# Graph network on one core: convolution sums by groups of four units, and four buffers for weighted rows in attention

**Profile.** The page is one execution under the profiler, slowest core; times in us unless marked ns, Lnnn a source line. Parts: engine busy times, 40 slices in busy tenths (PEclk is TensorE's granted clock), DMA queues, the critical chain, the costliest instruction groups (busy, mean ns, idle before and its releaser), DMA issues. The chain is left out here.

```text
span 6817.5 us, 113509 instructions
## 1 busy us (share of the span) xinstructions
PE 4733.9 (69%) x27409; PEld 3561.5 (52%) x27409; DVE 3630.8 (53%) x10995; ACT 2119.6 (31%) x6088; POOL 4810.2 (71%) x4797
## 2 busy tenths in 40 slices
PE   2699999999999995555555555556666666666655
PEld 2466666666666664444444444445455544554543
DVE  5688888888888887333333333333333333333334
ACT  3577777777777776000000000002000000000001
POOL 2777777777777764777777777773777777777775
PEclk7899999999999998555555555555555555555556
DMA  5777777777777766222222222222111111111115
GB/s 178 249 213 215 214 215 214 210 221 213 217 216 215 216 185 202 53 53 53 53 53 53 53 53 53 53 53 55 40 34 34 34 34 35 35 34 35 33 27 164
DMA packets 518284, 778.47 MB, mean 114 GB/s; under 512 B 144324, under 2 KB 394972, under 8 KB 517481
## 3 DMA queue, kind: packets, MB, share of 16 engines
q0 software_dynamic: 176288, 376.45, 21.9%
q1 hardware_dynamic: 303586, 359.85, 16.5%
q10 hardware_dynamic: 37783, 34.96, 1.6%
HBM read 693.70 MB, written 81.14 MB: 114 GB/s over the span
## 5 line engine op out<-in xcount | busy, mean ns | idle before, releaser
L1724 POOL DMA_INDIRECT c_g<-conv_table,c_idx x3128 | 2959.3, 946 | 1075.5 <-issue 951.8
L1803 PE MATMUL c_sums<-c_g,acc 128*128 x7040 | 1968.4, 440 | 1674.4 <-SPq L1687 1587.1
L1803 PEld LDWEIGHTS c_sums<-c_g,acc 128*128 128x128 f32 x7040 | 1625.1, 322 | 2170.7 <-issue 2159.1
L1036 POOL DMA_INDIRECT acc<-gat_table,ga_idx x1564 | 1590.2, 1017 | 639.0 <-issue 448.8
L1767 DVE TENSOR_TENSOR acc<-acc,c_sums 128x128 f32 (+1 forms) x1760 | 446.3, 254 | 2642.2 <-PE c_sums L1803 2426.4
L1415 PE MATMUL ga_sums<-ga_wg,ga_S 128*128 128x265 f32 x3520 | 916.9, 403 | 9.9 <-DVE ga_wg L1288 9.9
L1752 DVE TENSOR_SCALAR acc<-iota_row,c_dcol 128x128 f32<-128x128 f32 x3520 | 813.1, 325 | 1.4 <-issue 0.5
L1365 PE MATMUL ga_dstp<-ga_oht,ga_h 128*128 128x256 bf16 x5280 | 727.2, 274 | 7.2 <-DVE ga_prod L1221 7.2
L1415 PEld LDWEIGHTS ga_sums<-ga_wg,ga_S 128*128 128x128 f32 x3520 | 639.1, 191 | 177.0 <-issue 53.6
L1221 DVE SCALAR_TENSOR_TENSOR ga_prod<-acc,ga_a_dst,ga_dstp 128x512 f32<-128x512 f32 x880 | 623.5, 737 | 103.0 <-ACT acc L1073 96.7
L1908 ACT COPY acc<-t_tp 128x512 f32<-128x512 f32 (+1 forms) x25 | 14.3, 576 | 1988.0 <-PE t_tp L1926 1988.0
(11 more groups left out here) (247 smaller groups left out, 3632.8 us busy)
## 6 DMA issues: line engine op xcount, KB each, us to landing
ga_h<-h_parts SPq DMA_DIRECT2D x880, 192.0 KB
ga_dl<-dl_rows SPq DMA_DIRECT2D x110, 512.0 KB
c_g<-conv_table,c_idx POOLq DMA_INDIRECT x3128, 2.5
acc<-gat_table,ga_idx POOLq DMA_INDIRECT x1564
h_parts<-h_split SPq DMA_DIRECT2D x14, 1344.0 KB
gat_table<-h_out SPq DMA_DIRECT2D x14, 952.0 KB, 6.5
x_rows<-md_x SPq DMA_DIRECT2D x14, 896.0 KB, 7.0
fc_x<-x_rows ACTq DMA_DIRECT2D x98, 128.0 KB, 2.1
```

Source lines behind the costliest of these rows:

```text
L1036: pool.indirect_dma_start(G[:, (v * PC + j) * HROW:(v * PC + j + 1) * HROW], None, gat_table, bass.IndirectOffsetOnAxis(idx[:, c:c + 1], 0 ...
L1724: pool.indirect_dma_start(G[:, c % (2 * SLOTS), :], None, table, bass.IndirectOffsetOnAxis(idx[:, c:c + 1], 0)).then_inc(rows_in[c // 2 % ...
L1803: last = nc.tensor.matmul(sums[:, b % R, 0:width], S[:, u * CH + 2 * b + j, :], flat[:, bass.ds(slots[b] * (2 * width) + j * width, width) ...
```

**Old kernel.**

| what | value |
|---|---|
| median of 3 runs | 6812.67 us (6798.81 to 6825.41) |
| profiled execution, its own time | 6819.45 us |
| span in the profile | 6817.5 us |
| TensorE matmul busy | 4733.9 us (69%) |
| VectorE busy | 3630.8 us (53%) |
| ScalarE busy | 2119.6 us (31%) |
| GpSimd busy | 4810.2 us (71%) |
| TensorE from 1000 to 2000 us (attention) | 953.20 us busy, granted clock 0.99 |
| TensorE from 3200 to 4000 us (first convolution) | 420.57 us busy, granted clock 0.50 |

**Task.**

```python
def attention(h, src, dst, edge_attr):
    h = (h @ W.T).reshape(n, 8, 32)
    enc = relu(edge_attr @ edge_W.T + edge_b)
    alpha = sum(h[src] * a_src) + sum(h[dst] * a_dst) + sum(enc * h[dst])
    attn = segment_softmax(leaky(alpha, 0.2), dst)
    return segment_sum(h[src] * attn, dst) + bias

def gcn_conv(x, src, dst, W, b):
    h = x @ W                       # to 128, then to 64 columns
    return segment_sum(h[src] * norm, dst) + b   # with self loops

x = x + attention(relu(layernorm(x)), src, dst, edge_attr)
h = relu(layernorm(x))
c1 = relu(batch_norm(gcn_conv(h, ...)))
c2 = relu(batch_norm(gcn_conv(c1, ...)))
x = x + relu(concat(h, c1, c2) @ Wfc + bfc)
```

**Change tried.** The convolutions put the sums of four units side by side in one PSUM bank (4 x 128 or 4 x 64 columns). TensorE waits once for the rows, the one-hots and the freed bank of four units, and counts the four as finished together; VectorE waits once for each four. Attention gets four buffers of weighted rows (two before) and three of products (four before), with the waits moved accordingly. Three 128x128 softmax tiles go from tensors of their own into the work area.

```diff
-    QD = 4
+    QD = 3
...
+        t1, t2, ex = (from_work(P) for _ in range(3))
...
-        t1 = sb(ctx, "ga_t1", [P, P])
-        t2 = sb(ctx, "ga_t2", [P, P])
-        ex = sb(ctx, "ga_ex", [P, P])
-        wg = [sb(ctx, f"ga_wg{r}", [P, 2, WROW]) for r in range(2)]
+        wg = [sb(ctx, f"ga_wg{r}", [P, 2, WROW]) for r in range(4)]
...
-                    nc.vector.scalar_tensor_tensor(prod[k % QD], enc[r], ...
+                    nc.vector.scalar_tensor_tensor(prod[n % QD], enc[r], ...
...
-                    dve.wait_ge(sum_done, n + 3)
+                    dve.wait_ge(sum_done, n + 1)
...
-                        last = nc.tensor.matmul(sums[b % 2][:, 0:WROW], S[b % 4][:, j, :], wg[b % 2][:, j, :], start=j == 0, stop=j == 1)
+                        last = nc.tensor.matmul(sums[b % 2][:, 0:WROW], S[b % 4][:, j, :], wg[b % 4][:, j, :], start=j == 0, stop=j == 1)
...
     R = 4
-    AHEAD = 4
+    GROUP = 4
...
+        def part(n):
+            at = n % GROUP * width
+            return sums[:, n // GROUP % R, at:at + width]
...
-                        dve.wait_ge(sum_done, n + 1 + 2 * UL)
-                        dve.wait_ge(add_done, n + R)
+                        if b % GROUP == 0:
+                            dve.wait_ge(sum_done, n + GROUP + USED)
+                        dve.wait_ge(add_done, n + R * GROUP)
                         t = flat[:, bass.ds(tiles[b] * width, width)]
-                        nc.vector.tensor_tensor(t, t, sums[:, b % R, 0:width], ALU.add).then_inc(add_done, 1)
+                        nc.vector.tensor_tensor(t, t, part(n), ALU.add).then_inc(add_done, 1)
...
-                        pe.wait_ge(rows_ready, needs[b] & COUNTS)
-                        pe.wait_ge(onehot_done, n + 1)
-                        pe.wait_ge(add_done, n + 1 + R - AHEAD)
+                        if b % GROUP == 0:
+                            pe.wait_ge(rows_ready, needs[b + GROUP - 1] & COUNTS)
+                            pe.wait_ge(onehot_done, n + GROUP)
+                            pe.wait_ge(add_done, n + GROUP)
                         for j in range(2):
-                            last = nc.tensor.matmul(sums[:, b % R, 0:width], ...
+                            last = nc.tensor.matmul(part(n), ...
-                        last.then_inc(sum_done, 1)
+                        if b % GROUP == GROUP - 1:
+                            last.then_inc(sum_done, GROUP)
```

More of the change, by code:

```diff
@@ L1185, in _ @@
                 dve.sem_inc(add_done, 2)
-                for r in range(2):
+                for r in range(4):
                     nc.vector.memset(wg[r][:, :, S0:WROW], 1.0)
@@ L1220, in product @@
                     dve.wait_ge(dots_done, n + 1)
-                    nc.vector.scalar_tensor_tensor(prod[k % QD], enc[r], a_dst[:, r:r + 1], dst_p[r][:, :], ALU.add, ALU.mult).then_inc(prod_done, 1)
+                    nc.vector.scalar_tensor_tensor(prod[n % QD], enc[r], a_dst[:, r:r + 1], dst_p[r][:, :], ALU.add, ALU.mult).then_inc(prod_done, 1)
                 def leaky(m):
@@ L1285, in weigh @@
                         dve.wait_ge(wt_done, m + 2)
-                    dve.wait_ge(sum_done, n + 3)
+                    dve.wait_ge(sum_done, n + 1)
                     rows = G[:, bass.ds(slot * PROWS, PROWS)].rearrange("p (j c) -> p j c", c=HROW)[:, :, 0:S0].rearrange("p j (h d) -> p j h d", d=HCOLS)
-                    nc.vector.tensor_tensor(wg[b % 2][:, :, 0:S0].rearrange("p j (h d) -> p j h d", d=HCOLS), rows,
+                    nc.vector.tensor_tensor(wg[b % 4][:, :, 0:S0].rearrange("p j (h d) -> p j h d", d=HCOLS), rows,
                                             spread(wt[u][:, lane_of(2 * b):P], [[LANES, 2], [4, HEADS], [0, HCOLS]]), ALU.mult).then_inc(wg_done, 1)
@@ L1376, in dot @@
                     for j in range(4):
-                        last = nc.tensor.matmul(raw[j * LANES:(j + 1) * LANES, :], mask[:, at:at + LANES], prod[q % QD][:, j * P:(j + 1) * P],
+                        last = nc.tensor.matmul(raw[j * LANES:(j + 1) * LANES, :], mask[:, at:at + LANES], prod[n % QD][:, j * P:(j + 1) * P],
                                                 start=q == 0, stop=True, skip_group_check=True)
@@ L1775, in _ @@
                 make_frees(nc, dve, Link(dve, s_dve), free_f, free_row, s_ends, s_free)
-                dve.sem_inc(add_done, R)
+                dve.sem_inc(add_done, R * GROUP)
                 dve.wait_ge(s_lists, 32)
@@ L1798, in iteration @@
                         n = m * UL + b
-                        pe.wait_ge(rows_ready, needs[b] & COUNTS)
-                        pe.wait_ge(onehot_done, n + 1)
-                        pe.wait_ge(add_done, n + 1 + R - AHEAD)
+                        if b % GROUP == 0:
+                            pe.wait_ge(rows_ready, needs[b + GROUP - 1] & COUNTS)
+                            pe.wait_ge(onehot_done, n + GROUP)
+                            pe.wait_ge(add_done, n + GROUP)
                         for j in range(2):
-                            last = nc.tensor.matmul(sums[:, b % R, 0:width], S[:, u * CH + 2 * b + j, :],
+                            last = nc.tensor.matmul(part(n), S[:, u * CH + 2 * b + j, :],
                                                     flat[:, bass.ds(slots[b] * (2 * width) + j * width, width)], start=j == 0, stop=j == 1)
-                        last.then_inc(sum_done, 1)
+                        if b % GROUP == GROUP - 1:
+                            last.then_inc(sum_done, GROUP)
                         if fc and b == 0:
```

**Outcome.** Change in run time: +0.25%.

| what | before | after |
|---|---|---|
| median of 33 runs each, same chip | 6808.84 us (6794.47 to 6825.41) | 6824.35 us (6813.29 to 6840.12) |
| ratio to the kernel before | 1 | 1.0025 [1.0020, 1.0031] |
| span in the profile | 6817.5 us | 6821.1 us |
| TensorE matmul busy | 4733.9 us | 4318.7 us |
| VectorE busy | 3630.8 us | 3574.4 us |

What follows compares the result with a forecast made beforehand. The prediction took GpSimd's gathers to bound the convolutions. It summed 6812.7 us + up to 9 for the convolutions' tails + 0 to about 6816 us, range 6785 to 6850, with 0.80 for within 0.5%.

Steps and rivals of the forecast that it cites:

- A convolution is bound by GpSimd's gathers: Convolutions: one gather of 946 ns starts every 1.25 us and never waits for a free slot; TensorE and VectorE follow.
- the ring of 20 pairs: Convolutions: 20 pairs hold 50 us of gathers; four units need at most 4 pairs, about 10 us, so GpSimd should not wait.
- the last group runs together: End of each convolution: three units more, at most about 4.5 us, 9 us for two convolutions.
- The sum of the convolutions is 0 but for the tails: Convolutions: waits removed are of engines that wait anyway; only the ends add, up to 9 us.
- the wait that four buffers relax had been passed already: Attention, weighing: the addition ahead of each weighing waits for the same sum, so four weighted buffers change 0 us.
- the further dot that three product buffers wait for: Attention: a pair's second product waits for one dot more, 0.33 us, but those dots run or are over; costs little.
- Slower by 145 us if each second product waits for its dot: Attention, strongest way to slower: 440 second products lose 0.33 us each, TensorE too, about 6955 us; 0.11 for slower by over 0.5%.

**Why the prediction was right, and what its sum left out.**

The change puts the sums of the convolutions into groups of four units, and gives attention more buffers of weighted rows with fewer of products. The prediction was 6816 us, within 6785 to 6850, most likely within 0.5% of the time before; measured were 6824.35 us against 6808.84, ratio 1.0025 [1.0020, 1.0031]. The time fell into the range, but a range of 65 us can't tell terms of a few microseconds apart. By its terms the prediction saw 0 to 9 us more, and of these the 6816 us took about 3 without giving a reason; measured were 15.5 us more. The direction held, and so did the main point, that GpSimd's gathers bound the convolutions and the work saved behind them is worth nothing; but the sum lacked its larger term, gathers that take longer. So the number came out close in part by luck.

- *A convolution is bound by GpSimd's gathers, and the groups take nothing from that path.* Right. TensorE's matmuls in the convolutions fell by 351 us (1968.4 to 1617.2) and their idle time before rows rose by 510 us (1587.1 to 2097.2), and the time didn't fall. GpSimd's idle time in 500 us of the first convolution was 122.1 us in both kernels, all of it "issue", that is, time in which it waited for nothing that the profile shows.
- *Slots given back by fours don't stop GpSimd, as the ring of 20 pairs is 50 us of gathers.* Right: over both convolutions after the change GpSimd was idle for issue (952.2 us) and for the lists of indices that each convolution loads first (125.7 us), and never for a slot.
- *At the end of each convolution the last group runs together, at most 4.5 us each.* Right in kind, and within the bound: the way from the last gather to the next stage grew from 7.3 to 10.3 us in each, 6.0 us in all. Four units follow the last rows in both convolutions, where two did before: two more, and not the three allowed for. With the last four units one by one again it was 7.1 and 7.0 us.
- *The sum of the convolutions is 0 but for the tails.* This step failed. It took a gather as a constant 946 ns. The 3128 gathers took 8.2 us more (2967.5 instead of 2959.3 us), because 209 instead of 46 were held up and took over 955 ns, with a median of 944 ns in both kernels. Of the 167 gathers ahead of which a one-hot of VectorE (the matrix that marks each edge's destination) started by 140 to 80 ns, 166 took over 955 ns; before there were 38 such gathers, and 31 took over 955 ns. The groups did not add one-hots, there are 3520 in both kernels; they moved them to other moments. When the one-hots of the changed kernel took their source from PSUM and not from SBUF, 105 gathers met that moment and none was held up, all gathers together took 2957.8 us, and the time was 1.0011 [1.0003, 1.0020] of the kernel before. By the Trainium skill, SBUF — State Buffer, "SBUF: two separate sides", descriptors of a gather issued by GpSimd can't be written while a VectorE operation from SBUF to SBUF uses both of VectorE's ports. The traces agree in kind, though no run here shows which ports a one-hot used. But the loss per gather is far from a whole one-hot of 280 ns: the 167 gathers took 43 ns over the median in the mean.
- *In attention the wait that four buffers relax had been passed already, and the further dot that three product buffers wait for costs little.* Not contradicted: with the attention part alone the ratio was 1.0008 [1.0000, 1.0017], and its convolutions took what they took before. Whether attention costs up to 12 us or nothing stays open; attention varies by 15 us between single executions with the same code in it.
- *Slower by 145 us if each second product waits for its dot.* It didn't come: attention's 2223.6 us from first to last gather were 2219.6 us after. (6812.7 and 145 are 6958, not 6955.)

The main cause of the outcome is the grouping in the convolutions, which moves VectorE's one-hots to moments at which they hold up GpSimd's gathers and makes four units follow the last gather: alone it gave 1.0020 [1.0011, 1.0028], and in the trace 14.0 us from the first convolution's first gather to the end (4094.8 to 4108.8 us), of which 6.8 us are gathers held up by one-hots and 6.1 us are the tails, from the last gather to the next stage, that sum four units in a row; 1.1 us are spread over other steps. That the one-hots hold the gathers up when they read from SBUF, and not when they read from PSUM, is shown; why the loss is some tens of nanoseconds and hangs on those moments was not tried.

**What to carry to other kernels.**

Where one engine's fixed rhythm bounds a stage, as one gather every 1.25 us did here, work saved on the engines behind it was worth nothing, and batching them added what the last batch does after the rhythm has ended: measure the stretch from the last gather to the next stage. Then look whether the bound engine's own instructions get longer: the median of 944 ns did not move, only the count of those over 955 ns did. Where a VectorE instruction runs beside GpSimd's gathers and reads a constant, try that constant in PSUM: here it took this loss away, though the instruction itself became slower (342 instead of 293 ns).

**What was not expected.**

- A gather's duration hangs on some tens of nanoseconds in the timing of another engine: after the change with a one-hot starting 140 to 80 ns ahead of it 987 ns in the mean, with one starting within 20 ns of it 946 ns.
- TensorE's granted clock rose with the bursts, from 0.50 to 0.59 in the mean over the first convolution, though its matmuls were busy for 811 us of 1940 there and 1026 of 1950 before; it goes to and fro between its levels of 1.2 and 2.4 GHz. The time of the stage did not follow it: GpSimd's gathers set that.
- VectorE's one-hots became shorter without an edit of them, 325 to 293 ns in the mean. The hold-up goes the other way too: no one-hot that started in the first 450 ns of a gather took over 300 ns in either kernel, but of those that started 550 to 650 ns into one, 350 of 352 did before and 238 of 238 after, with 396 and 412 ns in the mean. Over 300 ns were 1536 of the 3520 one-hots before and 552 after the change. With the source in PSUM every one of the 3520 took 338 to 352 ns.
